# A routed two-expert layer in tiles of 256 rows, then of 256 and of 128 rows, with reordered steps around it

### What does this kernel compute?

```python
x = layernorm(x + attn(x))          # linear attention, 16 heads
x = layernorm(x + xattn(x, ctx))    # softmax attention, 16 heads
# mixture of 8 experts, each 256 -> 512 -> 256, 2 of 8 per token
g = gelu(xt @ wg1 + bg1)            # 64 wide
probs = softmax(g @ wg2)
top_vals, top_idx = top_k(probs, 2)
h = gelu(einsum('nd,edh->enh', xt, w_in))
o = einsum('enh,ehd->end', h, w_out)
y = einsum('ne,end->nd', gates, o)  # gates: top_vals at top_idx, else 0
x = layernorm(x + y)
```

### What does the change do?

The expert stage now takes BIG = 15 tiles of 256 rows and then SMALL = 9 of 128 rows (39 units of 128 rows where there were 46); the tables of expert and row number are worked out in three parts, the second behind the first hidden tile and the third inside the loop. The first tile's transpose and first product are steps of the attention pipeline's tail on PE (`turn:0`, `up:0`, `turn:1`), ahead of `cnt:1`, with their companions on ACT and DVE. The first scatters move forward on POOL between the `pw2` steps, constants and masks move in the first rounds, the padding rows written behind each bucket are 128 and no longer 256, and the read back and output give each partition 16 consecutive tokens instead of one of each batch.

```diff
-MAXT = (2 * NB * S + NE * (TW - 1)) // TW
+UNITS = (2 * NB * S + NE * (P - 1)) // P
+SMALL = NE + (UNITS - NE) % 2
+BIG = (UNITS - SMALL) // HALVES
+MAXT = BIG + SMALL
 FULL = -(-(2 * S * EARLY - NE * (TW - 1)) // TW)
 NX = 7
 CAP = NB * S + TW
...
+        def halves(t):
+
+            return HALVES if t < BIG else 1
+
+        def upto(t):
+
+            return HALVES * min(t, BIG) + max(t - BIG, 0)
+
+        def put_of(r, f):
+
+            return len(range(r, MAXT if f == 0 else BIG, 2))
 
...
             def tile_load(t):
                 if t >= NX:
-                    sp.wait_ge(s_y, 2 * (t - NX) + 2)
+                    sp.wait_ge(s_y, upto(t - NX + 1))
+                if t == BIG:
+                    sp.wait_ge(s_tables, 3)
+                n = halves(t)
                 first = sp.value_load(base[0:1, t:t + 1], min_val=0, max_val=NE * CAP)
-                sp.dma_start(TX[t % NX], rows_of(bass.ds(first, TW))).then_inc(s_tld[t % NX], 16)
+                sp.dma_start(TX[t % NX][:, 0:n, :], rows_of(bass.ds(first, n * P), n)).then_inc(s_tld[t % NX], 16)
 
...
             sp.wait_ge(s_pad, 1)
-            sp.wait_ge(s_blank2, 3)
             for e in range(NE):
                 behind = sp.value_load(pad[0:1, e:e + 1], min_val=0, max_val=NE * CAP - TW)
-                sp.dma_start(rows_of(bass.ds(behind, TW)).rearrange("p f w -> p (f w)"), blank2).then_inc(s_padded, 16)
+                sp.dma_start(bkt[bass.ds(behind, P), :], blank[:]).then_inc(s_padded, 16)
...
             for g in range(NB // GT):
                 sp.dma_start(PT[0][:, GT * g:GT * g + GT, :],
-                             parts[SPARE:SPARE + NB * S].rearrange("(b s) d -> s b d", s=S)[:, GT * g:GT * g + GT, :])\
+                             parts[SPARE:SPARE + NB * S].rearrange("(s b) d -> s b d", b=NB)[:, GT * g:GT * g + GT, :])\
                   .then_inc(s_yld[g], 16)
             for g in range(NB // GT):
                 sp.wait_ge(s_fy, GT * (g + 1))
-                sp.dma_start(out.rearrange("b p d -> p b d")[:, GT * g:GT * g + GT, :],
+                sp.dma_start(out.rearrange("b p d -> (b p) d").rearrange("(s b) d -> s b d", b=NB)[:, GT * g:GT * g + GT, :],
                              rows_all[:, GT * g:GT * g + GT, :]).then_inc(s_outs, 16)
...
-                     "pw0:14 qn:15 n1:14 x1b:14 n2:11 nr:12 "
-                     "sc:0 sc:1 pw0:15 sc:2 sc:3 n1:15 sc:4 x1b:15 sc:5 sc:6 pw2:12 sc:7 sc:8 sc:9 pw2:13 sc:10 sc:11 sc:12 sc:13 "
-                     "pw2:14 sc:14 sc:15 sc:16 sc:17 pw2:15 sc:18 sc:19")
+                     "pw0:14 qn:15 n1:14 x1b:14 n2:11 nr:12 pw0:15 "
+                     "sc:0 sc:1 n1:15 sc:2 x1b:15 sc:3 sc:4 sc:5 sc:6 sc:7 sc:8 pw2:12 sc:9 sc:10 sc:11 pw2:13 "
+                     "sc:12 sc:13 sc:14 sc:15 sc:16 sc:17 pw2:14 sc:18 sc:19 pw2:15")
...
-                     "ex0:13 ex1:13 ex2:13 ex3:13 X2T:11 K2:15 X1T:15 V2:15 lns:13 MTc:14 rec:13 QM0:15 gcp:11 ewh:16 "
-                     "ex0:14 ex1:14 ex2:14 ex3:14 lns:14 MTc:15 rec:14 X2T:12 ewh:17 ex0:15 ex1:15 ex2:15 ex3:15 X2T:13 gcp:12 "
-                     "lns:15 rec:15 gcp:13 X2T:14 gelu:3 gcp:14 X2T:15 gcp:15 gelu:4 exps:1 second:1")
+                     "ex0:13 ex1:13 ex2:13 ex3:13 X2T:11 K2:15 X1T:15 V2:15 lns:13 MTc:14 rec:13 QM0:15 gcp:11 "
+                     "ex0:14 ex1:14 ex2:14 ex3:14 ewh:16 MTc:15 lns:14 rec:14 X2T:12 ex0:15 ex1:15 ex2:15 ex3:15 X2T:13 gcp:12 ewh:17 "
+                     "lns:15 rec:15 gcp:13 X2T:14 gelu:3 gcp:14 high:0 X2T:15 gcp:15 gelu:4 exps:1 second:1 high:1")
...
+                n = halves(t)
+                hc = HC // n
+                for g in range(n):
                     for dst, signal in ((HF, s_hf), (HH, s_hh)):
-                        act.activation(dst[t % 2][:, 2 * g:2 * g + 2, :], chunks(bank[2 * (t % 2) + g], 2, TW),
+                        act.activation(dst[t % 2][:, hc * g:hc * g + hc, 0:n * P], chunks(bank[2 * (t % 2) + g], hc, n * P),
                                        ACT.Gelu, scale=2.0 / WSCALE).then_inc(signal, 1)
...
+                small(dve.tensor_copy(odd[:], ntile[:]))
+                small(dve.tensor_scalar(total[:], total[:], float(P), None, ALU.subtract))
+                over_steps(total[:], 0, ALU.is_gt)
+                small(dve.tensor_tensor(odd[:], odd[:], ntile[:], ALU.add))
                 small(dve.tensor_tensor(ntile[:], ntile[:], used[:], ALU.subtract))
                 starts(FULL)
-                tables(FULL, MAXT)
+                small(dve.tensor_scalar(start[:], start[:], float(BIG), None, ALU.min))
+                small(dve.tensor_scalar(room[:], start[:], -1.0, float(BIG), ALU.mult, ALU.add))
+                small(dve.tensor_tensor(ntile[:], ntile[:], room[:], ALU.min))
+                small(dve.tensor_tensor(big[:], used[:], ntile[:], ALU.add))
+                tables(FULL, BIG)
+
+            def small_tiles():
+
+                small(dve.tensor_copy(used[:], big[:]))
+                small(dve.scalar_tensor_tensor(ntile[:], big[:], -2.0, odd[:], ALU.mult, ALU.add))
+                starts(BIG)
+                tables(BIG, MAXT)
+
...
-            pipeline("XCTl:0 wl:1 qvsb:0 qmax:0 kmax:0 bofold:0 XCTl:1 wl:2 qsum:0 krec:0 masks:0 qvsb:1 qmax:1 kmax:1 womid:0 STm:0 qsum:1 krec:1 s0:0 R1:0 s1:0 XCTl:2 STm:1 qvsb:2 qmax:2 kmax:2 qsum:2 krec:2 s0:1 R1:1 s1:1 QM1:0",
+                if step == "low":
+                    tile_low(b)
+                if step == "whose":
+                    whose(b)
+            pipeline("XCTl:0 wl:1 consts:0 qvsb:0 qmax:0 kmax:0 bofold:0 XCTl:1 wl:2 qsum:0 krec:0 qvsb:1 qmax:1 kmax:1 womid:0 masks:0 STm:0 qsum:1 krec:1 s0:0 R1:0 s1:0 XCTl:2 STm:1 qvsb:2 qmax:2 kmax:2 qsum:2 krec:2 s0:1 R1:1 s1:1 QM1:0",
...
-                     "mx0:14 mx1:14 mx2:14 mx3:14 QM1:15 R2:12 O2T:13 nr:13 s2:12 ewl:15 n2:12 mx0:15 mx1:15 mx2:15 mx3:15 "
-                     "R2:13 s2:13 O2T:14 nr:14 n2:13 full:0 R2:14 s2:14 ewl:16 n2:14 O2T:15 nr:15 R2:15 s2:15 n2:15 ewl:17 blank:0 "
-                     "choice1:1 choice2:1 gate1:1 dest:1 gate2:1 other:0")
+                     "mx0:14 mx1:14 mx2:14 mx3:14 QM1:15 R2:12 O2T:13 nr:13 s2:12 mx0:15 mx1:15 mx2:15 mx3:15 n2:12 "
+                     "R2:13 s2:13 ewl:15 O2T:14 nr:14 n2:13 full:0 R2:14 s2:14 n2:14 ewl:16 O2T:15 nr:15 R2:15 s2:15 n2:15 ewl:17 "
+                     "low:0 whose:0 choice1:1 choice2:1 gate1:1 dest:1 gate2:1 low:1 whose:1")
...
             hidden_low(0)
+            big_tiles()
             for t in range(MAXT):
...
                 gated(t)
+                if t == FULL:
+                    small_tiles()
...
+            def up(t, e):
+
+                pe.wait_ge(s_tTl, t + 1)
+                if t >= 2:
+                    pe.wait_ge(s_hf, upto(t - 1))
+                    pe.wait_ge(s_hh, upto(t - 1))
+                n = halves(t)
+                hc = HC // n
+                wi_h, wi_l = (EW_v[:, e, lo, 0, :].rearrange("p (k h) -> p k h", k=KC) for lo in range(2))
+                for h in range(HC):
+                    last = split3(pe, bank[2 * (t % 2) + h // hc][:, h % hc * n * P:(h % hc + 1) * n * P],
+                                  lambda c: wi_h[:, c, h * P:(h + 1) * P], lambda c: wi_l[:, c, h * P:(h + 1) * P],
+                                  lambda c: TXh[t % 2][:, c, 0:n * P], lambda c: TXl[t % 2][:, c, 0:n * P])
+                last.then_inc(s_up, 1)
+
+            def down(t, e):
+
+                loaded = None
+                n = halves(t)
+                pe.wait_ge(s_hl, upto(t + 1))
+                if t >= 2:
+                    pe.wait_ge(s_y, upto(t - 1))
+                wo_h, wo_l = (EW_v[:, e, lo, 1, :].rearrange("p (k d) -> p k d", k=HC) for lo in range(2))
+                for h in range(HC):
+                    for i, (a, b) in enumerate(((HH, wo_h), (HH, wo_l), (HL, wo_h))):
+                        for f in range(n):
+                            last = pe.matmul(bank[4 + t % 2][:, f * D:(f + 1) * D], a[t % 2][:, h, f * P:(f + 1) * P],
+                                             b[:, h, :], start=(h == 0 and i == 0 and f == 0),
+                                             stop=(h == HC - 1 and i == 2 and f == n - 1))
+                    if h == 0 and t + 2 < MAXT:
+                        loaded = expert_of(t + 2)
+                last.then_inc(s_dn, 1)
+                return loaded
...
+                if step == "turn":
+                    tile_turn(b)
+                if step == "up":
+                    pe.wait_ge(s_tables, 1)
+                    pe.wait_ge(s_ewl, 2 * NE)
+                    held[b] = expert_of(b)
+                    up(b, held[b])
...
-                     "ao2:14 x2T:13 pv:15 gh:13 x2T:14 ao2:15 gh:14 cntpre:0 lg:1 x2T:15 gh:15 lg:2 cnt:1")
+                     "ao2:14 x2T:13 pv:15 gh:13 x2T:14 ao2:15 gh:14 cntpre:0 lg:1 turn:0 x2T:15 gh:15 lg:2 up:0 turn:1 cnt:1")
+
+            e, e_next = held[0], expert_of(1)
```

(72 more changed lines are left out.)

96 lines of the change are left out of this document (44 added, 52 removed).

### Where does the old version spend its time?

The page is one execution under the profiler, slowest core; times in us unless marked ns, Lnnn a source line. Parts: engine busy times, 40 slices in busy tenths (PEclk is TensorE's granted clock), DMA queues, the critical chain, the costliest instruction groups (busy, mean ns, idle before and its releaser), DMA issues.

```text
span 462.6 us, 12453 instructions
## 1 busy us (share of the span) xinstructions
PE 372.2 (80%) x4100; PEld 302.9 (65%) x4100; DVE 308.6 (67%) x853; ACT 230.3 (50%) x537; POOL 227.3 (49%) x294
## 2 busy tenths in 40 slices
PE   2757999999999999997966563679999999999200
PEld 1546777777778777776745442459999999998200
DVE  2766898888888888886737548145555555665193
ACT  2434667666666666676534443044444444444034
POOL 7243466656665656764375463613333333333363
PEclk9998999999999999998878775769999999999855
DMA  7420012222201222210112115543333333311294
GB/s 233 152 71 7 10 63 70 71 70 72 68 11 64 69 69 71 70 40 11 47 60 93 59 70 187 185 118 91 95 94 96 96 92 99 97 47 47 99 354 149
DMA packets 24492, 41.28 MB, mean 89 GB/s; under 512 B 3632, under 2 KB 15024, under 8 KB 24432
## 3 DMA queue, kind: packets, MB, share of 16 engines
q1 hardware_dynamic: 18512, 28.06, 20.1%
q0 software_dynamic: 3744, 10.33, 6.2%
q10 hardware_dynamic: 2176, 2.10, 1.4%
HBM read 25.64 MB, written 14.83 MB: 88 GB/s over the span
## 4 chain that ended last, share of the span: by engine, by line
PE 66%; issue 7%; DVE 7%; POOL 5%; ACT 5%; another core or an unknown queue 4%; DMA 3%; SPq 0%; POOLq 0%; ACTq 0%; DVEq 0%
PE bank L305 23%; PE bank L1494 12%; PE bank L1162 10%; PE bank L1167 4%; POOL bkt L473 4%; PE bank L1404 3%; PE bank L1387 3%; PE bank L1408 2%; PE bank L1462 2%; PE bank L1300 2%; ACT rows_all L659 2%; PE bank L1288 2%; PE bank L1302 1%; DVE fst L1130 1%
## 5 line engine op out<-in xcount | busy, mean ns | idle before, releaser
L543 POOL DMA_INDIRECT parts<-QKT,rows_all x46 | 44.2, 961 | 91.7 <-DVE QKT L1098 83.9
L305 PE MATMUL bank<-QS,EW 128*128 128x256 f16 x368 | 66.3, 278 | 7.3 <-DVE XB L1072 4.2
L1081 DVE TENSOR_TENSOR R<-scratch,QV 128x512 f16<-128x512 f32 x46 | 31.8, 692 | 58.8 <-ACT scratch L725 37.7
L458 POOL TENSOR_TENSOR rstd<-veps,neghalf 128x1 f32<-128x1 f32 x48 | 39.6, 826 | 51.0 <-DVE veps L805 50.6
L1494 PE MATMUL bank<-EW,QV 128*128 x368 | 57.0, 279 | 2.5 <-DVE R L1081 2.5
L725 ACT ACTIVATE scratch<-bank 128x512 f32<-128x512 f32 x46 | 27.9, 606 | 59.9 <-PE bank L305 43.6
L305 PE MATMUL bank<-XB,EW 128*128 128x256 f16 x184 | 51.2, 278 | 1.9 <-issue 1.9
L305 PEld LDWEIGHTS bank<-QS,EW 128*128 x368 | 36.6, 100 | 13.6 <-issue 9.1
L1494 PEld LDWEIGHTS bank<-EW,QV 128*128 128x128 f16 x368 | 36.6, 100 | 8.1 <-issue 3.3
L473 POOL DMA_INDIRECT bkt<-REC,dest x32 | 32.1, 1002 | 18.3 <-DVE REC L847 10.0
L1009 DVE TENSOR_REDUCE NM<-bank 128x4 bf16<-128x512 f32 x64 | 39.5, 680 | 0.9 <-PE bank L1353 0.8
(11 more groups left out here) (227 smaller groups left out, 956.1 us busy)
## 6 DMA issues: line engine op xcount, KB each, us to landing
rows_all<-bkt SPq DMA_DIRECT2D x23, 262.0 KB, 2.8
scratch<-w_in SPq DMA_DIRECT2D x8, 512.0 KB, 3.3
scratch<-w_out SPq DMA_DIRECT2D x8, 512.0 KB
bkt<-scratch SPq DMA_DIRECT2D x8, 262.0 KB
XC<-x SPq DMA_DIRECT2D x16, 128.0 KB, 3.3
XC<-ctx SPq DMA_DIRECT2D x16, 128.0 KB, 3.3
EW<-parts SPq DMA_DIRECT2D x8, 256.0 KB, 7.2
EW<-parts ACTq DMA_DIRECT2D x8, 256.0 KB, 7.8
```

The lines of the kernel that those rows point to most:

```text
L305: last = pe.matmul(dst, a(c), b(c), start=(c == 0 and i == 0), stop=(c == n - 1 and i == 2))
L458: pool.tensor_tensor(rstd[n][p][:], veps[n][p][:], neghalf[:, 0:1], ALU.pow).then_inc(s_rs[n], 1)
L543: pool.indirect_dma_start(parts, bass.IndirectOffsetOnAxis(ap=home[:, t, f:f + 1], axis=0), Y[t % 2][:, f, :], None).then_inc(s_put[t % 2] ...
L1081: dve.tensor_tensor(HL[t % 2][:, part, :], HF[t % 2][:, part, :], HH[t % 2][:, part, :], ALU.subtract)\
```

### How fast was the old version?

| what | value |
|---|---|
| median of 3 runs | 460.75 us (459.48 to 462.0) |
| profiled execution | 464.32 us, span 462.6 us |
| busy PE / DVE / ACT / POOL over the span | 372.2 / 308.6 / 230.3 / 227.3 us |
| 210 to 300 us (last attention rounds, routing): PE busy | 59.1 of 90 us |
| 330 to 390 us (tiles): PE, DVE, ACT busy | 60.0, 36.1, 28.9 of 60 us |
| 440 to 462 us (read back, norm, output): PE, DVE busy, DMA share | 0.0, 14.7 of 22 us, 0.77 |

### What did the forecast say?

The prediction took the tile stage to be bound by TensorE and summed 460.75 - 17.5 (tile stage) - 1.5 (last tile) - 1 (read back) = 440.75 us, with 0 for routing and first rounds; it predicted 440.7 us, range 434 to 447.5 us.

### Did it help?

The kernel now needs 4.0% less time.

The changed kernel takes 442.4 us (440.88 to 445.19) where the kernel before takes 461.09 us (459.48 to 462.0): a ratio of 0.9596, 95% interval 0.9564 to 0.9629. That is 18.7 us less, and inside the forecast range of 434 to 447.5 us. The profiled execution of the changed kernel took 445.19 us with a span of 443.4 us; that of the kernel before took 464.32 us, 3.2 us above its median, so a few us of any difference between these two traces belong to the single execution.

A forecast was written before the change was run, and what follows sets the result against it.

The forecast's parts named there:

- 17.5 us for the tile stage: Tile stage from the fourth tile's transpose: 103.9 instead of 121.4 us, 17.5 us less.
- 0 for all that lies ahead of it: Routing before the fourth tile: gains and delays expected to cancel, 0, give or take 3 us.
- The small tile, 3.1 us: Tile stage: each of nine small tiles allowed 3.1 us, 27.9 us in all.
- My own 2.9 us: Tile stage: a small tile's transpose 0.22, up 1.4 and down 1.31 us on TensorE, 26.4 us for nine.
- the allowance of 0.2 us for VectorE: Tile stage: small tile raised from 2.9 to 3.1 us because VectorE's work is nearly as long.
- the first rounds, "nothing": First attention rounds: the swaps there give nothing.
- What I had set against each other in the routing: Routing valley: scatters in GpSimd's idle 5.75 us and half of 17.25 us padding, against up:0 before cnt:1; 0, give or take 3.
- 1.5 us for the shorter last tile: Behind the tile stage: one store instead of two and shorter last downs, about 1.5 us less.
- 1 us for the longer runs of the read back: Read back, paced by VectorE, which keeps its work: longer runs per partition give perhaps 1 us.
- The way to slower: Small tiles still 5.68 us each, one tile more costs 5.7, last scatters 3.5 us later: 470 us; chance of slower 0.02.

### Why was the prediction right, and by what errors?

I predicted 440.7 us; the measured time was 442.4 us, so 18.7 us less where I had summed 20. The direction and the size hold. The main cause of the outcome is the one named: the tile stage is bound by TensorE, and nine tiles of 128 rows behind fifteen of 256 do less work than 23 of 256. From the fifth tile to the last one gated that gave 10.5 us. With all tiles of 256 rows and the rest of the change kept, the kernel took 459.1 us; so 16.6 of the 18.7 us between the two kernels hang on the small tiles with their padding. But two terms of the sum were wrong: 17.5 us for the tile stage was 7 us too much, and 0 for all that lies ahead of it was 6.5 us too little. That they cancelled, and the total came out 1.7 us off, was luck.

**The small tile, 3.1 us, was too short.** I took the start-to-start time of 128-column matmuls from the attention rounds, 0.06 us, came to 2.9 us for a small tile, allowed 3.1, and had 17.5 us for the stage. That rate belongs to weights at fixed addresses. In the tile stage the address hangs on the expert's number, and TensorE's stream has 16 more instructions in an up, 8 in a down, and a load of the next number. A matmul of 256 columns lasts 0.109 us and covers them; one of 128 columns lasts 0.055 us and doesn't. The first step from one small tile to the next took 3.05 us, the others 4.1 to 4.3 us; the 7 us by which the stage missed the forecast are 0.8 us for each of the nine. With one fixed expert in the small tiles, and nothing else changed, a small tile took 2.87 us and the kernel 436.1 us in place of 442.5; with the numbers alone read earlier it took 439.8 us. My own 2.9 us was the array's pace, right to within 0.1 us; the allowance of 0.2 us for VectorE was not needed (it was busy 10.8 of 15 us at the pace of 2.87 us), and the real limit, TensorE's instruction stream, was in no term.

The Trainium skill, "TensorE: Matmul & The Clock Gate", section "Wait — 56ns, not 53.3ns?", gives 55 to 56 ns for 128-column matmuls at full clock; the 55 ns of this trace agree. It adds that with hardware decode off the sequencer spends about 62 ns per matmul, which becomes the bound when the array needs less. The steps of 55 ns here lie below that, so this is not the bound in these kernels; the 83 to 90 ns of the small tiles come with the address instructions and go with them.

**The stretch ahead of the tiles, 0 us, and the first rounds, "nothing", were too little.** Some 6.5 us of the measured gain lie ahead of the fifth tile. The swaps in the first rounds (constants, masks and two steps of the first batch done in another order) were the part I dismissed: with them alone put back the kernel took 448.0 us, 5.5 us more, and between the traces of the kernel before and of the changed one the fourth round comes 3.7 us earlier. I looked for no bound there, while the profile had the middle rounds' TensorE at 57.5 of 60 us busy, which hands a late start straight to the end.

**What I had set against each other in the routing did act, with other sizes.** I had let the scatters in GpSimd's idle time and the halved padding gain what the first tile, placed ahead of the count, loses. That the first product ahead of the count delays the last scatters was right: it costs 2.2 us between the last gate logits and the last count, which the scatter destinations need, and with no tile ahead the kernel took 440.4 us, 2.0 less. But with that product alone moved behind the count it took 442.6 us, no difference, though the count came 1.9 us earlier. That the scatters fill GpSimd's idle time was right too, but their order matters most because the first tile now stands in front of the last batch: with the old order alone the kernel took 450.7 us, 8.2 more. These numbers don't add up to the 2.1 us that all of the change without small tiles gave (5.5 + 1.2 - 2.0 would be 4.7 without the scatters); they share one stretch, and what of it takes 2 to 3 us back is open. The difference in padding, 128 rows for 256, was not tried alone; in the kernel before, the load of the fourth tile waited 1.7 us for it after the last scatter had landed, and in the changed kernel that wait is gone.

**The end.** I had 1.5 us for the shorter last tile and 1 us for the longer runs of the read back per partition. From the last tile gated to the end it was 1.6 us less, where I had summed 2.5; with the old layout alone the kernel took 443.7 us, 1.2 us more, but the intervals overlap. Right within what these runs can tell.

**The way to slower** that I named, small tiles at 5.68 us bound by ScalarE, VectorE and the store, did not come: with TensorE's stream relieved (one fixed expert) these engines kept up with 2.87 us.

### What carries over to other kernels?

When a tile is halved, the array's time halves, but the instructions of the stream that feeds it need not: here the up kept all 16 of its address instructions. Count what stands between the matmuls, register arithmetic for run-time addresses and value loads above all, and read the step between starts and the weight loads' busy share, since matmul busy time hides the gap. Load run-time values where matmuls are long. And a pipeline whose middle is full carries a shift in its first rounds to the end, so a small reorder there can be worth more than its own length.

### What did the runs show of the hardware that I had not expected?

- An address that depends on a register costs TensorE's stream time of its own: with 16 such instructions among 24 matmuls of 128 columns the up took 2.0 us (388.00 to 389.98), with none 1.34 us.
- Reading one number from memory into a register of TensorE in mid-tile left a hole of 0.38 us where address instructions had already held up the stream, and moving nine such loads away was worth 2.7 us. With the address instructions gone and the loads kept (rows of 0.30 us) there was no hole.
- After waits of 14 to 16 us the granted clock is at half speed when the fourth tile comes: from 300 to 305.2 us it is 0.62 on average, that is 1.2 GHz for most of the stretch, where TensorE had stood idle before; and from the fourth tile's transpose to the next it takes 7.6 to 8.1 us in place of 5.68 in the kernel before, where TensorE had been at work for 4.9 us by then. A part of what an early start wins is paid back so.
